# Cross-attention in eight head groups: another order of the first group, and fewer warm-up transposes

**Profile.** How to read it: one execution, slowest core, us unless ns; L and a number is a source line. 1 busy time by engine, 2 the same in 40 slices (tenths; PEclk the granted TensorE clock), 3 DMA queues, 4 the chain that set the end, 5 groups by cost and what they waited for, 6 DMA issues and landing times.

```text
span 138.5 us, 2202 instructions; the slowest of 8 cores (137.6 to 138.5 us)
## 1 busy us (share of the span) xinstructions
PE 128.2 (93%) x701; PEld 106.7 (77%) x701; DVE 116.6 (84%) x237; ACT 105.9 (76%) x202; POOL 18.6 (13%) x28
## 2 busy tenths in 40 slices
PE   5965899959999999999999999999999999999881
PEld 5953487738887888888888878888888888978870
DVE  0349689789988999799979998999798899999672
ACT  4329999499989896979797849988998698685330
POOL 3003303040003000300120021000920060000000
PEclk9999999999999999999999999999999999999999
DMA  4399999999999999999999999999999997000002
GB/s 138 108 340 292 311 305 335 339 353 349 327 342 335 324 286 310 327 311 347 360 331 337 339 346 341 329 290 285 327 338 331 308 319 267 19 0 0 0 0 76
DMA packets 12682, 37.13 MB, mean 268 GB/s; under 512 B 1664, under 2 KB 1920, under 8 KB 12672
## 3 DMA queue, kind: packets, MB, share of 16 engines
q1 hardware_dynamic: 12672, 37.00, 81.6%
HBM read 36.73 MB, written 0.26 MB: 267 GB/s over the span
## 4 chain that ended last, share of the span: by engine, by line
PE 46%; DVE 28%; ACT 9%; DMA 6%; issue 6%; SPq 2%; POOL 1%; DVEq 0%; ACTq 0%
DVE low L469 19%; PE project_bank L632 8%; PE project_bank L634 8%; PE project_bank L633 8%; DMA raw<-in_weights 6%; ACT probs L370 4%; PE score_bank L705 3%; ACT high L342 3%; PE out_bank L648 3%; PE heads_bank L728 3%; PE turn_bank L681 3%; PE out_bank L644 2%; PE out_bank L645 2%; DVE probs L490 2%; DVE high L463 2%
## 5 line engine op out<-in xcount | busy, mean ns | idle before, releaser
L469 DVE TENSOR_TENSOR low<-raw,high 128x1024 fp32r<-128x1024 f32 (+1 forms) x70 | 79.1, 1163 | 7.1 <-ACT high L342 6.7
L342 ACT CAST high<-raw 128x1024 fp32r<-128x1024 f32 (+1 forms) x64 | 59.2, 953 | 8.6 <-DMA raw<-in_weights 6.4
L632 PE MATMUL project_bank<-high,ct_high 128*128 128x512 f32 x64 | 26.8, 419 | 1.5 <-DVE low L469 1.5
L634 PE MATMUL project_bank<-high,ct_low 128*128 128x512 f32 x64 | 25.1, 392 | 0.0
L633 PE MATMUL project_bank<-low,ct_high 128*128 128x512 f32 x64 | 25.0, 391 | 0.0
L286 POOL TENSOR_TENSOR probs<-bias_in,mask_add 128x512 f32<-128x512 f32 x8 | 12.2, 1528 | 81.0 <-DMA bias_in<-in_bias 81.0
L370 ACT ACTIVATE probs<-probs,neg_max 128x128 f32<-128x128 f32 x32 | 12.5, 391 | 6.4 <-DVE neg_max L480 6.4
L632 PEld LDWEIGHTS project_bank<-high,ct_high 128*128 128x128 f32 x64 | 12.1, 188 | 3.8 <-DVE low L469 2.0
L632 PE MATMUL project_bank<-high,xt_high 128*128 128x512 f32 x32 | 13.0, 406 | 1.4 <-DVE low L469 1.0
L634 PEld LDWEIGHTS project_bank<-high,ct_low 128*128 128x128 f32 x64 | 12.0, 188 | 2.7
L633 PEld LDWEIGHTS project_bank<-low,ct_high 128*128 128x128 f32 x64 | 12.1, 189 | 1.9
(11 more groups left out here) (115 smaller groups left out, 182.9 us busy)
## 6 DMA issues: line engine op xcount, KB each, us to landing
raw<-in_weights SPq DMA_DIRECT2D x56, 512.0 KB, 18.0
raw<-in_weights SPq DMA_DIRECT2D x16, 256.0 KB, 7.7
bias_in<-in_bias SPq DMA_DIRECT2D x8, 256.0 KB, 17.9
router_sb<-in_router SPq DMA_DIRECT2D x1, 272.0 KB, 17.2
ct_in<-in_ctx_t SPq DMA_DIRECT2D x1, 256.0 KB, 2.8
x_in<-in_x SPq DMA_DIRECT2D x1, 256.0 KB, 6.4
lora_sb<-in_lora_b SPq DMA_DIRECT2D x1, 256.0 KB, 18.8
out<-y SPq DMA_DIRECT2D x2, 128.0 KB, 1.8
```

The source lines that it names most:

```text
L342: nc.scalar.copy(high[:, m % SPLIT_SLOTS, columns(m)], raw[:, m % RAW_SLOTS, columns(m)]).then_inc(act_high, 1)
L469: nc.vector.tensor_tensor(low[:, n, cols], raw[:, m % RAW_SLOTS, cols], high[:, n, cols].bitcast(F32), ALU.subtract).then_inc(dve_low, 1)
L632: nc.tensor.matmul(project_bank(w, g)[:], rows_high[:, c, :], w_high, start=(c == 0), stop=False)
L634: last = nc.tensor.matmul(project_bank(w, g)[:], rows_low[:, c, :], w_high, start=False, stop=(c == C - 1))
```

**Starting point.**

- time, median of 3 runs: 142.14 us (142.12 to 143.3)
- profiled execution: its time, its span: 140.6 us, 138.5 us
- TensorE matmuls, busy: 128.2 us (93%)
- VectorE busy: 116.6 us (84%), of which low parts L469 79.1 us in 70, mean 1163 ns
- ScalarE busy: 105.9 us (76%), of which high parts L342 59.2 us in 64, mean 953 ns
- GpSimd busy: 18.6 us (13%)
- memory: 37.13 MB, mean 268 GB/s

**Task.**

```python
def _L0_xattn_ref(hidden_states, key_value_states, attention_mask, position_bias, ln_weight, w_q, w_k, w_v, w_out):
    x = _rmsnorm(hidden_states, ln_weight)
    h_q = (x @ w_q.T).reshape(b, lq, H, DH)                   # H = 32 heads of DH = 128
    h_k = (key_value_states @ w_k.T).reshape(b, lk, H, DH)
    h_v = (key_value_states @ w_v.T).reshape(b, lk, H, DH)
    score = jnp.einsum('bqhd,bkhd->bhqk', h_q, h_k) + position_bias[None]
    score = softmax of score where the mask allows, 0 elsewhere
    attn = jnp.einsum('bhqk,bkhd->bqhd', score, h_v).reshape(b, lq, H * DH)
    return hidden_states + attn @ w_out.T

x = x + _L0_xattn_ref(_layernorm(x), ctx_4096, mask, ...)     # x is 128 x 512 for one core
x = x + _L0_ffn_ref(_layernorm(x), route_w, A, Bw)            # best of 8 experts, rank 16
```

**Modification.** In group 0 the order becomes keys, values, queries; the scores of group 0 come behind the first key unit of group 1, and norm of group 0 behind the second. The low parts of units 2 and 6 go to VectorE. The activation that loads Exp's table on ScalarE moves from the step of the second key block to that of the second query block. The loads of mask and first bias, and the steps at which x, the first values and the first bias are handled, move with the order. TensorE transposes the identity 18 times in front, and not at all behind the first key block.

```diff
-WARM_UP = 30
-BETWEEN_FIRST = 16
+WARM_UP = 18
...
-    order = k[:2] + [("turn_x",)] + k[2:] + q + [("turn_k", 0)] + v[:2] + [("turn_q", 0)] + v[2:] + [("scores", 0)]
+    order = k + v[:1] + [("turn_x",)] + v[1:2] + [("turn_k", 0)] + v[2:] + q + [("turn_q", 0)]
...
-        order += k1 + [("norm", g - 1)] + k2 + q1 + q2 + [("turn_p", g - 1), ("turn_k", g)]
+        order += k1 + ([("norm", g - 1)] + k2 if g > 1 else [("scores", 0)] + k2 + [("norm", 0)]) + q1 + q2 + [("turn_p", g - 1), ("turn_k", g)]
...
-FIRST_POOL_HIGHS, FIRST_POOL_LOWS = set(), {2, 6}
+FIRST_POOL_HIGHS, FIRST_POOL_LOWS = set(), set()
...
+                if unit == ("q", 0, 1, 1):
+                    sp.dma_start(mask_in[:], mask).then_inc(mask_loaded, 16)
                 if unit == ("q", 0, 3, 1):
-                    sp.dma_start(mask_in[:], mask).then_inc(mask_loaded, 16)
-                if unit == ("k", 1, 2, 2):
                     load_bias(0)
...
-                if step == ("v", 0, 1, 1):
+                if step == ("q", 0, 3, 1):
                     pool.wait_ge(mask_ready, 1)
                     masked_bias(0)
...
-                    if step == ("k", 0, 1, 1):
+                    if step == ("q", 0, 1, 1):
                         nc.scalar.activation(warm[:, 1:2], ident[:, 0:1], ACT.Exp)
...
-                    if step[0] == "v" and step[1] and UNIT_NO[step] == LAST_UNIT_NO[step[:2]]:
+                    if step[0] == "v" and UNIT_NO[step] == LAST_UNIT_NO[step[:2]]:
                         move_values(step[1])
...
-                    if step == ("turn_q", 0):
-                        move_values(0)
...
-                    if step == ("k", 0, 2, 1):
+                    if step == ("v", 0, 0, 1):
                         low_x()
...
-                    if step == STEPS[0]:
-                        for n in range(BETWEEN_FIRST):
-                            nc.tensor.transpose(turn_bank[:, 0:S], ident[:], ident[:])
```

**Outcome.** Slower: a run takes 5.4% more time than it did.

The changed kernel is slower: 1.054 times the kernel before, 95% interval 1.047 to 1.060, measured on one chip. The kernel before had a median of 142.13 us there; the changed one took 149.02 and 149.53 us. Executions in which cores of one die run at a lower clock throughout are left out of every comparison in this document; of the changed kernel these are two, of 159.05 and 159.89 us. The profiled execution took 149.02 us, its span is 147.2 us.

What follows compares the result with a forecast made beforehand. The prediction took TensorE, dense from 90 us, to set the end, with transfers ending earlier. It summed 142.14 - 0.8 - 1.0 + 0.3 to about 140.6 us, range 139.3 to 142.5.

Steps and rivals of the forecast that it cites:

- a gain of 0.8 us: First group: shorter chain to x_norm plus ScalarE's 1.28 us table load leaving the urgent rounding stretch, together 0.8 us saved.
- The 1.0 us from norm behind the second key unit: At 27 to 30 us: k2's low parts before norm(0) fill most of TensorE's 1.00 and VectorE's 0.94 us idle; 1.0 us saved.
- The 1.1 us from GpSimd's low parts: Chain to x_norm: VectorE's 128x1 operation, 1.25 us beside GpSimd's low part, 0.15 for neighbours; chain about 1.1 us shorter.
- The price: On VectorE: two half-size low parts cost 1.3 us, by half of 1163 ns each, spread over units that come anyway.
- The clock at the start: TensorE without the 16 turns may fall back in clock: 0.3 us charged on average, 3 us if four or five units slow.
- That the end moves by what TensorE loses in the first group: TensorE is dense from 90 us, so the end moves by its first-group gain or loss, unless VectorE gives it back.

**Why the prediction was wrong.**

**The main cause.** The forecast was 140.6 us, faster by 1 per cent; it came out slower by 5.4 per cent. The new order puts turn_q, the transposes of the query rows, directly behind the last query block on TensorE. Between the two ScalarE must copy the query rows out of project_bank, and its program has the rounding of four full units of the next group, with the table load among them, ahead of that copy. TensorE waited 4.22 us for the copy, and then ran a while at the lower clock. With nothing in front of the copy the wait is 0.68 us; of the other 3.5 us, 1.4 us are the table load with its activation, 1.9 us the last two roundings, and the rest the end of an earlier one. With only those roundings moved behind the copy, the kernel took 1.0025 times the kernel before (0.9985 to 1.0064): the whole loss was gone from the time. The Trainium skill, ScalarE: Activation LUTs, section What ACT_TABLE_LOAD costs, gives about 1283 ns for the load and about 2.66 us with the drain; the load agrees (1.28 us), while here the next activation started 1.29 us after the load did, and the measurement decides.

**The step that failed.** The prediction moved the table load out of the stretch where rounding is urgent, "for a later one", counted that with the shorter chain to x_norm as a gain of 0.8 us, and had no term for what stands behind the load in the later stretch. That the load stood on the path was right: in the kernel before, the chain of work that ended last ran through it at 12.33 us. But its new place, and the roundings beside it, are ahead of a copy that TensorE waits for. These are the rows of the kernel before:

```profile
16.25 2.72 ACT L342 CAST high<-raw 128x512 fp32r<-128x512 f32 x5
19.00 0.59 ACT L351 COPY q_rows<-project_bank 128x512 f32<-128x512 f32 x1
20.63 0.60 PE L681 MATMUL turn_bank<-ident,q_rows 128*128 128x128 f32 x4
```

The copy stood behind half-size roundings only, and two value blocks on TensorE covered it before turn_q. In the new order nothing covers it, and the stall of 4.22 us and the 2.7 us that slow matmuls cost behind it stood at nothing in the sum. The trace of the kernel before held all that was needed: the roundings of 1 us for a full unit and 0.6 us for a half one, the load, and the rule in the code by which roundings run three to four units ahead.

**The 1.0 us from norm behind the second key unit.** It did not come. VectorE had been idle 0.94 us at 27 to 30 us, waiting for exponentials; in the changed kernel it waited 3.62 us for the scores instead, since they too hang on the late copy. With the copy ahead of the roundings and all transposes of the identity put back the kernel was at 1.0005 of the old one. So nothing of the 1.0 us is left in the time; since the early copy has a price of its own (TensorE then waits 1.55 us for the first low part of group 1), what the new order gains or costs by itself was not measured.

**The 1.1 us from GpSimd's low parts.** The duration was read rightly, and the chain to x_norm did get 1.1 us shorter. These are the rows of the changed kernel:

```profile
13.42 0.16 DVE L506 TENSOR_TENSOR small<-small 128x1 f32<-128x1 f32 x1
13.61 0.55 DVE L520 TENSOR_SCALAR x_norm<-x_in,mean_var,small 128x512 f32<-128x512 f32 x1
```

The 128x1 operation takes 0.16 us instead of 1.25, and from the first use of x to the end of x_norm the profiled core needs 3.3 us (10.88 to 14.16 us) instead of 4.4 (8.52 to 12.95 us). But in the kernel before, the chain that ended last did not run through that operation; it ran through the table load and then through a low part of GpSimd, at 15.96 us. In the changed kernel's profiled core it does run through x_norm, behind an x that landed 2.4 us later (0.5 us by the median of the cores). No gain was left at the end even with the stall removed. The price was also added up wrongly: two halves of 1163 ns are 1.2 us, not 1.3, and a half-size low part measures 0.69 us, so 1.4 us for two.

**The clock at the start.** The prediction saw the risk there: 0.3 us on average, 3 us at worst. The clock did fall: matmuls of the second key block started 0.43 us apart instead of 0.23. (The idle stretch "from about 6.3 to 10.61 us" was read too long, since the first key block runs at 6.38 to 7.33 us in it; the changed kernel waited 3.10 us before the second block.) But the kernel before with the same few transposes of the identity took 0.996 times its own time (0.992 to 0.999), so a cold start cost that kernel nothing. In the changed kernel with the copy ahead of the roundings, putting them back gave nothing measurable either (1.0005 against 1.0025). With the stall still there it is open, between nothing and 1.5 per cent. The costly fall was the other one, behind the stall: turn_q took 1.12 us instead of 0.44, six matmuls 2.55 instead of 1.38 and the scores 1.71 instead of the 0.89 they take at full clock, together 2.7 us by the chain of waits of that core. The Trainium skill, TensorE: Matmul & The Clock Gate, section Wait — 56ns, not 53.3ns?, gives 426.7 and 215.7 ns between starts of 512 columns at 1.2 and 2.4 GHz; the 0.43 us here agrees, while the faster distance is 0.23 us, a little longer, and the measurement decides.

**That the end moves by what TensorE loses in the first group.** In the changed kernel it moved by more: 6.8 us of lag at the end of group 0 were 8.3 us at group 7. Only 0.8 us came back. Another 2.0 us were added between groups 3 and 4, where the shifted phase put GpSimd's mask addition on VectorE's work ahead of heads_low, the low part of the heads. With that addition made to wait, TensorE's wait for heads_low, 0.94 to 1.86 us, fell to at most 0.29 us; that the kernel's time follows was not separated from noise (1.048 against 1.054), though one trace of each on one chip has the last groups 1.0 us earlier. As a rule it does not hold: with the copy ahead of the roundings the first group ended 2.1 to 3.3 us later than in the old order with few transposes of the identity, on the same chip, and at group 7 only 0.3 to 1.2 us were left.

**What to carry to other kernels.**

When the order of work changes, walk through each engine's queue on its own, not only the one that multiplies: a short copy that the next step waits for must not stand behind work for the group to come, and a table load must fall where its engine is idle. In this kernel the stalled engine paid twice, 4.22 us for the stall and 2.7 us for the slower clock behind it, and the shift then moved everything that is paced by transfers against everything that is paced by that engine. Warm-up work in front is worth testing by leaving it out: the kernel before lost nothing without 28 of its 46 transposes of the identity.

**What the hardware showed that I had not expected.**

- A GpSimd operation of 128x512 lengthens a VectorE instruction that starts beside it, by 1.0 to 1.1 us in these cases: a cast from 0.69 to 1.79 us, a tensor_scalar of 128x512 from 0.55 to 1.66 us and a two-input subtraction from 1.23 to 2.18 us on other cores, and in the kernel before a 128x1 operation from 0.15 to 1.25 us. It was less where the VectorE instruction started later: subtractions in the kernel before that started 0.5 to 1.1 us behind the addition took 1.46 to 1.91 us instead of 1.23. Beside the cast the addition itself took 1.65 to 2.31 us instead of about 1.3. The Trainium skill, GPSIMD Engine Reference, section 8. Key points, says that GpSimd shares its SBUF interfaces with VectorE and contends with instructions in a 2-port mode or with two SBUF inputs. The subtractions and the 128x1 operation, which have two such inputs, agree; in which mode the cast ran, no trace here shows. A subtraction that had run for 0.6 us when the addition started kept its time, and so did heads_low, which has one input in PSUM, on a core where it started during the addition; the tensor_scalar above had started 0.09 us ahead of it and did not.
- The granted clock in a stretch can read 1.00 while matmuls start at the lower level's distance: in the changed kernel's core 2 the stretch 12 to 15 us shows 1.00, and matmuls of 128x512 start 0.43 us apart. The distance between starts is the surer sign at the beginning of a trace.
- Behind a wait of 4.22 us the granted clock read 0.50 over 30 to 33 us, and the work there took 2.7 us longer than at full clock, on top of the wait.
